# Reordering the first thirteen steps of a two-layer attention kernel

## The diff under test

The warm-up has 13 idle products in place of 18. `ident_bf` is made first on ScalarE. The first chunk's products go part by part, q and k in turn, instead of all of q and then all of k. Later chunks are spread keys first, in other banks, and the ScalarE copies of the two key halves are two stages. ScalarE builds two of the `spread` matrices and VectorE four, instead of three each. v of both sequences is one stage in step 3, and the two halves of the centred weights are one stage in step 10. GpSimd's `pooled` comes in step 2 instead of before step 0, and `x_bp` stays in step 2.

```diff
-SPREADS_BY_ACT = range(0, 3)
-SPREADS_BY_DVE = range(3, 6)
+SPREADS_BY_ACT = range(0, 2)
+SPREADS_BY_DVE = range(2, 6)
-WARM_UP = 18
+WARM_UP = 13
-BESIDE = [("high", 1), ("spread_q", 1), ("middle", 1), ("spread_k", 1), ("v", 0), ("spread_q", 2), ("spread_k", 2), ("consts", 0),
-          ("centre", 0), ("stack", 1), ("spread_q", 3), ("spread_k", 3), ("v", 1), ("centre", 1), ("lowrank", 0), ("scales", 0), ("x_bp", 0)]
-BESIDE_AT = (0, 0, 1, 1, 3, 4, 5, 5, 6, 9, 8, 9, 11, 10, 12, 18, 2)
+BESIDE = [("high", 1), ("spread_k", 1), ("spread_q", 1), ("middle", 1), ("spread_odd", 1), ("pooled", 0), ("x_bp", 0), ("v", 0),
+          ("spread_k", 2), ("spread_q", 2), ("spread_odd", 2), ("spread_k", 3), ("spread_q", 3), ("spread_odd", 3), ("stack", 1),
+          ("centre", 0), ("lowrank", 0), ("scales", 0)]
+BESIDE_AT = (0, 1, 1, 1, 1, 2, 2, 3, 4, 5, 5, 8, 9, 9, 9, 10, 12, 18)
-             [("warm_up", 0), ("stats", 0), ("apply", 0), ("fill", 2), ("make_spread", 0), ("turned", 0), ("stats", 1), ("make_spread", 1), ("qk", 0), ("apply", 1), ("fill", 2),
-              ("high", 0), ("middle", 0), ("turned", 1), ("spread_q", 0), ("make_spread", 2), ("spread_k", 0), ("qk", 1), ("pooled", 0)]]
+             [("warm_up", 0), ("consts", 0), ("make_spread", 0), ("stats", 0), ("apply", 0), ("fill", 2), ("turned", 0), ("stats", 1), ("make_spread", 1),
+              ("qk", 0), ("apply", 1), ("fill", 2), ("high", 0), ("middle", 0), ("turned", 1), ("spread_first", 0), ("make_spread", 2), ("qk", 1)]]
-        v_bank = [pv_bank[:, S:2 * S], pv_bank[:, 0:S]]
+        v_bank = [pv_bank[:, 0:S], pv_bank[:, S:2 * S]]
-        spread_bank = [[score_bank[(2 * c + 2) % RING], score_bank[2 * c % RING]] for c in range(CHUNKS)]
-        centre_bank = [pv_bank[:, 0:S], pv_bank[:, 0:S]]
-        lowrank_bank = pv_bank[:, S:S + P]
+        spread_bank = [[score_bank[(CHUNKS - c) % RING], score_bank[(CHUNKS - 1 - c) % RING]] for c in range(CHUNKS)]
+        centre_bank = pv_bank
+        lowrank_bank = pv_bank[:, 0:P]
...
# TensorE
+            def v(_):
+                pe.wait_ge(xnT_done, N)
+                pe.wait_ge(part_rest, 3)
+                for n in per_seq:
+                    for t in range(TT):
+                        ins = nc.tensor.matmul(v_bank[n][:, tile_of(t)], xnT[n][:, tile_of(t)], w1c("v"), start=True, stop=True)
+                ins.then_inc(v_mm, 1)
...
+            def spread_first(_):
+                wait_made(0)
+                for part in range(3):
+                    for a in range(2):
+                        pe.wait_ge((part_hi, part_mid, part_lo)[part], a + 1)
+                        for i in range(CHUNK):
+                            if a == 1 and part == 0:
+                                pe.wait_ge(part_rest, i + 1)
+                            ins = nc.tensor.matmul(first_bank[a][i][:, 0:S], spread[:, i, a, part, :], parts[0][:, a, part, :],
+                                                   start=(part == 0), stop=(part == 2))
+                        if part == 2:
+                            ins.then_inc((spread_q_mm, spread_k_mm)[a], 1)
...
+            def spread_k(c):
+                wait_made(c)
+                if c == 1:
+                    pe.wait_ge(q_first, 1)
+                elif c == 2:
+                    pe.wait_ge(k_spread, GROUP)
                 else:
+                    pe.wait_ge(q_spread, 1)
+                spread_side(c, 1)
             def spread_q(c):
+                pe.wait_ge(k_spread, CHUNK if c == 1 else GROUP * c)
                 spread_side(c, 0)
...
+            def centre(_):
+                pe.wait_ge(pooled_done, 1)
+                pe.wait_ge(v_done, 4)
+                for half in range(2):
+                    ins = nc.tensor.matmul(centre_bank[:, half_of(half)], w2c("centre"), w2c("ffn", 4 * P)[:, half_of(half)], start=True, stop=True)
+                ins.then_inc(centre_mm, 1)
             def lowrank(_):
                 pe.wait_ge(w4_in, 16)
-                pe.wait_ge(v_done, 4)
+                pe.wait_ge(centred_done, 1)
```

More of the change, by code:

```diff
@@ L510, in make_spread @@
             def make_spread(i):
-                if i < 2:
+                if i == 0:
                     act.wait_ge(spread_base_in, 16)
-                    for j in SPREADS_BY_ACT[2:] if i else SPREADS_BY_ACT[0:2]:
+                    for j in SPREADS_BY_ACT:
                         nc.scalar.activation(spread[:, j].rearrange("p a b c -> p (a b c)"), spread_base[:, 0:SPREAD_COLS], ACT.Copy,
@@ L538, in middle_part @@
                     copy(parts[n][:, a, 1, :], rest[n][:, a, :], part_rest, 2 * n + a + 1, part_mid)
-            def spread_q(c):
[L542 to L559, removed]
@@ L561, in centre @@
-            def centre(half):
-                copy(centred[:, :, :].rearrange("p a b -> p (a b)")[:, half_of(half)], centre_bank[half], centre_mm, half + 1, centred_done)
+            def spread_first(_):
+                act.wait_ge(set_by_pool, K_SET_BY_POOL[0])
+                act.wait_ge(set_by_dve, 1)
+                act.wait_ge(spread_k_mm, 1)
+                for m in range(GROUP):
+                    _, j, half = head(m)
+                    rows = slice(half * HALF, half * HALF + ROWS)
+                    nc.scalar.activation(k_stack[0][rows, half, j, :], first_bank[1][j][rows, 0:S], ACT.Copy).then_inc(k_spread, 1)
@@ new lines, in copy_keys, with spread_odd @@
+            def copy_keys(c, half):
+                rows = slice(half * HALF, half * HALF + ROWS)
+                nc.scalar.activation(k_stack[0][rows, half, chunk(c), :].rearrange("p j s -> p (j s)"), spread_bank[c][1][rows, :],
+                                     ACT.Copy).then_inc(k_spread, CHUNK)
+            def spread_k(c):
+                act.wait_ge(spread_k_mm, c + 1)
+                copy_keys(c, 0)
+            def spread_odd(c):
+                copy_keys(c, 1)
+            def spread_q(c):
+                act.wait_ge(spread_q_mm, c + 1)
+                nc.scalar.activation(q_stack[0][:, chunk(c), :].rearrange("p j s -> p (j s)"), spread_bank[c][0][:, :], ACT.Copy).then_inc(q_spread, 1)
@@ L564, in lowrank @@
+            def centre(_):
+                copy(centred[:, :, :].rearrange("p a b -> p (a b)"), centre_bank[:, :], centre_mm, 1, centred_done)
             def lowrank(_):
@@ L617, in _ @@
             run_plan(core=core,
-                     stages={"make_spread": make_spread, "turned": turned, "high": high_part, "middle": middle_part, "spread_q": spread_q, "spread_k": spread_k, "consts": consts, "centre": centre, "lowrank": lowrank, "fc_raw": fc_raw_stage,
+                     stages={"make_spread": make_spread, "turned": turned, "high": high_part, "middle": middle_part, "spread_first": spread_first,
+                             "spread_k": spread_k, "spread_q": spread_q, "spread_odd": spread_odd, "consts": consts, "centre": centre, "lowrank": lowrank, "fc_raw": fc_raw_stage,
                              "proj_turn": proj_turn, "centre_fc": centre_fc, "send_max": send_max, "yT": yT_copy, "x2turn": x2turn,
@@ L665, in make_spread @@
                     dve.wait_ge(spread_base_in, 16)
-                    for j in SPREADS_BY_DVE[0:1] if i == 1 else SPREADS_BY_DVE[1:]:
+                    for j in SPREADS_BY_DVE[0:2] if i == 1 else SPREADS_BY_DVE[2:]:
                         nc.vector.tensor_scalar(spread[:, j].rearrange("p a b c -> p (a b c)"), spread_base[:, 0:SPREAD_COLS], pair_mask(j), None,
@@ L682, in low_part, with spread_first @@
                         nc.vector.tensor_tensor(parts[n][:, a, 2, :], rest[n][:, a, :], parts[n][:, a, 1, :], ALU.subtract).then_inc(part_lo, 1)
[L684 to L692, removed]
-                dve.wait_ge(v_pads, 3 * N)
[L694 to L698, removed]
+            def spread_first(_):
+                dve.wait_ge(spread_q_mm, 1)
+                for j in range(CHUNK):
+                    nc.vector.tensor_copy(q_stack[0][:, j, :], first_bank[0][j][:, 0:S]).then_inc(q_first, 1)
+            def v(_):
+                dve.wait_ge(v_mm, 1)
+                dve.wait_ge(v_pads, 3 * N)
+                for n in per_seq:
+                    for a in range(2):
+                        src = v_bank[n].rearrange("p (t a h d) -> p t a h d", t=TT, a=2, d=DK)[:, :, a]
+                        bias = w1c("bv").rearrange("p (o a h d) -> p o a h d", o=1, a=2, d=DK)[:, :, a]
+                        nc.vector.tensor_tensor(v_hat[n][:, :, a, :, 16 * a:16 * a + DK], src, bias.broadcast_to([P, TT, H // 2, DK]),
+                                                ALU.add).then_inc(v_done, 1)
             def scales(_):
@@ L844, in _ @@
                      stages={"stats": stats_a0, "apply": apply, "make_spread": make_spread, "high": high_part, "middle": low_part,
-                             "spread_q": spread_q, "v": v, "scales": scales,
+                             "spread_first": spread_first, "v": v, "scales": scales,
```

(37 more changed lines are left out.)

## The computation

```python
x = x + softmax_attention(layernorm(x))      # 16 heads of 8 features, scale 1/sqrt(8)
x = x + ffn(layernorm(x))                    # xn @ W + pooled(xn) @ disha
x = x + linear_attention(layernorm(x))       # elu(q)+1, elu(k)+1
x = x + ternary_ffn(layernorm(x))            # relu(h)**2 between two ternary products
```

## Where the time went without the edit

| what | value |
|---|---|
| median of 3 runs | 86.03 us (85.98 to 86.73) |
| profiled execution, its own time | 85.78 us |
| its span, slowest core (8 cores: 83.0 to 84.2) | 84.2 us |
| busy: TensorE, VectorE, ScalarE, GpSimd | 71.6, 59.3, 47.3, 32.6 us |
| first max product, step 0 | 13.97 us |
| first exponent's product, step 13 | 28.26 us |
| `spread` built by GpSimd | 12.69 to 17.08 us |
| stacks of sequence 1: DMAs issued | 23.84 to 25.14 us, landing 4.2 to 4.9 us later |
| step 16 (first of sequence 1) begins | 30.93 us |

### One profiled run, no edit

How to read it: one execution, slowest core, us unless ns; L and a number is a source line. 1 busy time by engine, 2 the same in 40 slices (tenths; PEclk the granted TensorE clock), 3 DMA queues, 4 the chain that set the end, 5 groups by cost and what they waited for, 6 DMA issues and landing times.

```text
span 84.2 us, 2071 instructions; the slowest of 8 cores (83.0 to 84.2 us)
## 1 busy us (share of the span) xinstructions
PE 71.6 (85%) x540; PEld 45.6 (54%) x540; DVE 59.3 (70%) x185; ACT 47.3 (56%) x104; POOL 32.6 (39%) x52
## 2 busy tenths in 40 slices
PE   2999968888694859999996999999998899696970
PEld 1334535766473534554452556453987487595860
DVE  3858388899585669998887508519727989886770
ACT  0761866867675467777767586874335327402600
POOL 5963209999000000399999930370000351000000
PEclk9999999999999999999999999999999999999999
DMA  0987950193018800000000000000000000002001
GB/s 2 247 170 275 363 184 0 52 245 85 8 21 208 147 1 2 8 6 2 0 2 8 2 0 2 4 8 0 0 0 0 0 4 0 0 4 67 3 0 62
DMA packets 3451, 4.61 MB, mean 55 GB/s; under 512 B 376, under 2 KB 2712, under 8 KB 3432
## 3 DMA queue, kind: packets, MB, share of 16 engines
q1 hardware_dynamic: 3008, 3.95, 17.0%
q10 hardware_dynamic: 432, 0.53, 3.0%
HBM read 3.40 MB, written 1.05 MB: 53 GB/s over the span
## 4 chain that ended last, share of the span: by engine, by line
PE 70%; DVE 12%; issue 8%; ACT 6%; DVEq 1%; ACTq 0%
PE pv_bank L1025 11%; PE score_bank L985 9%; PE max_bank L1033 8%; PE max_bank L973 8%; PE score_bank L909 3%; PE max_bank L853 3%; DVE neg_max L712 3%; PE turn_max_bank L1009 2%; PE max_bank L1130 2%; ACT k_stack L558 2%; PE max_bank L1075 2%; PE score_bank L1122 1%; DVE rest L674 1%; PE score_bank L1130 1%; PE score_bank L898 1%
## 5 line engine op out<-in xcount | busy, mean ns | idle before, releaser
L712 DVE TENSOR_REDUCE neg_max<-max_bank 128x2 f32<-128x512 f32 x32 | 21.5, 688 | 4.4 <-PE max_bank L973 4.1
L586 ACT ACTIVATE probs<-score_bank 128x512 f32<-128x512 f32 x32 | 17.9, 593 | 7.3 <-PE score_bank L985 7.2
L973 PE MATMUL max_bank<-k_stack,q_stack 128*128 128x256 bf16 x64 | 13.9, 274 | 1.2 <-DVE neg_max L712 1.2
L985 PE MATMUL score_bank<-q_stack,k_stack 128*128 128x256 bf16 x64 | 13.5, 273 | 0.1
L1025 PE MATMUL pv_bank<-probs,v_hat 128*32 128x256 f32 x128 | 10.0, 390 | 0.2 <-issue 0.2
L973 PEld LDWEIGHTS max_bank<-k_stack,q_stack 128*128 128x128 bf16 x64 | 6.1, 97 | 6.1 <-issue 4.6
L1033 PE MATMUL max_bank<-blank 128*128 128x512 bf16 x22 | 7.9, 524 | 1.6 <-DVE blank L625 1.6
L985 PEld LDWEIGHTS score_bank<-q_stack,k_stack 128*128 128x128 bf16 x64 | 5.8, 98 | 2.2 <-issue 1.5
L426 POOL TENSOR_TENSOR rstd_f<-var_eps_f,half_pow 128x2 f32<-128x2 f32 x2 | 1.4, 710 | 12.4 <-DVE var_eps_f L645 12.4
L485 POOL TENSOR_SCALAR spread<-spread_base 128x768 bf16<-128x768 bf16 x2 | 4.4, 2204 | 3.7 <-DVE parts L682 3.7
L1033 PEld LDWEIGHTS max_bank<-blank 128*128 128x128 bf16 x22 | 2.7, 128 | 5.5 <-issue 5.1
(11 more groups left out here) (230 smaller groups left out, 150.6 us busy)
## 6 DMA issues: line engine op xcount, KB each, us to landing
w_sb<-w SPq DMA_DIRECT2D x1, 904.0 KB, 6.3
w_sb<-w SPq DMA_DIRECT2D x1, 512.0 KB, 6.9
qk_parts<-parts SPq DMA_DIRECT2D x2, 192.0 KB, 3.2
k_stack<-qk_parts SPq DMA_DIRECT2D x2, 192.0 KB, 4.2
q_stack<-qk_parts SPq DMA_DIRECT2D x2, 192.0 KB, 4.9
w_sb<-w ACTq DMA_DIRECT2D x1, 258.0 KB, 5.2
x_sb<-x SPq DMA_DIRECT2D x2, 128.0 KB, 2.7
xT_sb<-xT SPq DMA_DIRECT2D x1, 256.0 KB, 7.0
```

The source lines that it names most:

```text
L586: nc.scalar.activation(probs[:, e % PROBS_RING, :], score_bank[e % RING][:, :], ACT.Exp, scale=SCALE).then_inc(exp_done, 1)
L712: nc.vector.tensor_reduce(neg_max[:, m // GROUP, :, m % GROUP], max_bank[m % RING][:, :].rearrange("p (t s) -> p t s", t=TT), AX.X, ALU.ma ...
L973: return nc.tensor.matmul(out_cols, q_stack[n][:, j, tile_of(t)], k_stack[n][:, half, j, :], start=True, stop=True)
L985: return nc.tensor.matmul(score_bank[e % RING][:, tile_of(t, S)], k_stack[n][:, half, j, tile_of(t)], q_stack[n][:, j, :], start=True, sto ...
```

## A guess before measuring

Up to about 28 us the reduces that free the max banks set the pace, then TensorE is the limit. Gains 0.8 + 0.5 + 0.7 = 2.0 us take 86.03 to 84.0, set at 84.1; 8 in 10 between 83.3 and 85.1.

## On the chip

New time over old: 1.0453, so slower.

The change made the kernel slower: 89.81 us (median of 4 runs, 89.27 to 90.19) against 86.38 us for the kernel before (median of 4), a ratio of 1.0453 (95% interval 1.0379 to 1.0528). The ratio is taken over the fast runs alone, so it is not the quotient of the two medians. The forecast was 84.1 us.

The account below looks back on a forecast made before the run.

Parts of the forecast that it names:

- From 28 us on everything moves earlier as a block, by as much as step 13 does: From 28.2 us TensorE is the limit and untouched, so the gain is how much sooner step 13 begins.
- the term for the wait: At step 16, the second sequence's stacks land only shortly before needed and may become the new wait: 84.1 instead of 84.0.
- The warm-up could be 0.8 us shorter: At the start, 13 idle products end near 7.1 us, so transposes start about 0.9 us earlier; counted as 0.8.
- Issuing q and k products in turn gives 0.3 us at most: Interleaved q and k spread products shorten the first key copy's wait by at most 0.3 us, mostly inside the 0.8.
- The early `ident_bf` frees 0.5 us: At step 8, the 1.12 us wait for ident_bf goes; v's second half, 0.49 us, moves ahead, leaving 0.5 us.
- one stage for v and for the centred weights 0.7 us: Before step 13, both round trips for the second v go, other idle time is only partly closed: 0.7 us.
- The strongest other side: With five fewer idle products, work up to 14 us might take twice its time: 2.5 us more, 86.6 us.
- The chance of slower, 0.05: For the whole kernel, the chance given to a time slower by over 1%: 0.05.

## Looking back

### Why the prediction was wrong

**The main cause.** The reordered steps reach the second sequence (step 16 of 32) before its stacks, the operands that are loaded through DRAM, have landed, and TensorE stands idle there for 2.1 to 2.7 us. On six of eight cores of the profiled execution its granted clock then falls from 1.00 to 0.50 (2.4 to 1.2 GHz) for about 3.4 us (a mean of 0.61 over 4.40 us on the slowest core). With ten idle products put into that wait, and nothing else changed, the clock stayed at 0.998 or more on all eight cores of the profiled execution and the kernel took 84.63 us instead of 89.81. The reverse holds too: the old kernel with only its stack loads held back took 93.63 us, and 88.11 with idle products in the wait. The Trainium skill, page "TensorE: Matmul & The Clock Gate", section "HAM oscillation — how this bites in real kernels", tells of the same kind of loss: a wait for a DMA lets the gate throttle again, and the next work starts cold. The traces agree (the same product takes 0.27 us before the fall, 0.42 after it), though on three of the six cores the fall came 0.4 to 0.9 us after the wait had ended.

**How 3.4 us at half clock came to cost 5.2.** The 5.2 us that filling the wait gave back fall in two. With GpSimd's two subtractions begun later, the first fall still there, the kernel took 86.04 us: the first fall costs 1.4 us (86.04 less 84.63, from two chips whose old kernel agreed within 0.14 us), and 3.8 us (89.81 less 86.04) come from what follows. The delayed cores reach the `yT_raw` copies, which TensorE's next products need, when GpSimd is about to begin its 2.50 us burst or is already in it. On the slowest core a VectorE cast of otherwise 0.28 us takes 2.47, TensorE idles 2.8 us, and the clock falls again, to 0.50 from 47.5 to 54.1 us. Two other cores idled as long and did not fall again; they ended at 85.1 and 85.5 us against 88.6, so most of the 3.8 us is the second fall. The Trainium skill, page "SBUF — State Buffer", section "SBUF: two separate sides", says that VectorE and GpSimd share a port pair as an exclusive lock, which the one that starts first holds for the whole instruction, where the VectorE operation has two SBUF inputs or runs in a two-port mode. The traces agree in part. A small VectorE subtraction with two SBUF inputs took 2.13 to 2.24 us beside the burst on three cores and 0.16 us ahead of it on core 0, where two reciprocals read from PSUM took 0.59 us beside the burst, as in the kernel before. The cast has one input, and no run shows the mode it runs in. The duration goes further than one instruction, as VectorE was held 3.32 us through eight GpSimd instructions of 0.42 us each.

**Point by point.**

- *From 28 us on everything moves earlier as a block, by as much as step 13 does.* This is the step that failed, with the term for the wait in it. Step 13 (the first exponent's product) moved by 2.6 to 3.6 us on the eight cores, but step 16 (the first of the second sequence) by only 0.9 to 2.2. The loads that step 16 needs stand in the queue behind the first row-max transfer, so the first of them moved with step 8 on every core (by 1.6 us on core 1, now the slowest, and 2.2 on core 5, the slowest before) and got nothing of what was gained behind it. The forecast named this wait and gave it 0.1 us; it costs TensorE 2.1 to 2.7 us of standing still. Three cores of the old kernel already waited there for 0.4 to 0.9 us, and the forecast read only core 5, which did not. Even so the wait alone would have left a gain: cores 0 and 3, with the wait and no fall, moved by 1.7 and 1.8 us at step 16 and ended just as much earlier, at 82.1 and 82.2 us. That this is near the forecast is luck: a front that gained more than was summed, less a wait that was longer. What the forecast left out is that standing still there lowers the clock.
- *The warm-up could be 0.8 us shorter.* On core 5 the transposes moved from 8.14 to 7.04 us, on core 2 not at all, as they had begun at 7.03. With 13 idle products alone the old kernel took 0.9978 of its time (0.9939 to 1.0017): the term is within the noise by itself. On some cores the weights of q landed up to 0.99 us too late for it, and more cores waited for the stacks. In nine of those ten executions one to three cores had a mean clock of 0.98 or less, against 5 of 14 for the old kernel on the same chip; where they fell is not known.
- *Issuing q and k products in turn gives 0.3 us at most.* Too small: on core 5 step 0 moved by 1.11 us and step 7 by 1.70, 0.6 more. This and the next figures are read from where the steps begin; no run had one of these edits alone.
- *The early `ident_bf` frees 0.5 us, one stage for v and for the centred weights 0.7 us.* The first is right: from step 7 to step 8 the lead grew by 0.48 us. The second was undersized: from step 8 to step 13 it grew by 1.4 us, to 3.56.
- *The strongest other side: fewer idle products cost the clock before 14 us, 86.6 us.* The clock was the right thing to fear, in the wrong place and for the wrong cause. In the profiled execution it held at 1.00 from 8.5 to 28 us on all cores.
- *The chance of slower, 0.05,* was far too small: with eight cores and the slowest as the metric, one core that falls twice is enough, and in each of the four executions one core's mean was 0.94. The old kernel is not free of falls either: in 7 of its 21 executions beside the other runs one or two cores had a mean of 0.98 or less, and one with a core at 0.941 took 91.63 us.

### What to carry to other kernels

When steps are pulled forward, follow each load that the later steps need back to its issue, and to what it stands behind in the queue, and ask whether it moves by as much. Look for that wait on every core, not on the slowest alone. A wait of 2 us on TensorE can cost more than 2 us: fill it with idle products into a bank that the next real product overwrites, or keep it out. And read the clock and the count of products by stretch and by core, never the busy share alone.

### What had not been expected of the hardware

- The length of the idle stretch alone does not decide whether TensorE's clock falls. In the changed kernel a core that idled 2.06 us fell and cores that idled 2.23 and 2.41 us did not; with the loads held back in the old kernel, cores idle for 2.64 and 2.65 us kept their clock and one idle for 2.42 lost it. What tells them apart was not settled.
- A VectorE cast was held for a whole burst of GpSimd instructions, not for one. Splitting GpSimd's work from 2 pieces to 8 made the burst 3.33 us instead of 2.50 and the held cast 3.32 us instead of 2.47.
- The weights that q needs land at times that differ by over 1 us between cores: its first product waited up to 1.45 us for them on one core and not at all on the next, in the same execution.
